# Masked query copies of an attention layer on GpSimd instead of VectorE

## What was changed

An image's two masked copies are one GpSimd operation, a product of the queries and the mask's columns, both broadcast to 2 x 256 elements, not two VectorE operations of 256 elements with a scalar each. In the loop it stands in the same chunk as before, behind GpSimd's keeping of a row tile; the first image's stands behind GpSimd's additions ahead of the loop. The waits and the semaphore that it raises are the same.

```diff
@@ GpSimd
+            def l2_mask(b, u):
+                pool.wait_ge(l2["q"], b + 1)
+                if not isinstance(b, int) or b >= 2:
+                    pool.wait_ge(l2["sc"], 4 * b - 4)
+                pool.tensor_tensor(qm2[:, u, :, :], q2[:, u, :].unsqueeze(1).broadcast_to([P, 2, HW]),
+                                   cst("mask2").unsqueeze(2).broadcast_to([P, 2, HW]), ALU.mult).then_inc(l2["qm"], 1)
+
             def l2_step(*at):
                 row_rs(0, row_tile(at[9]))
                 row_keep(0, row_tile(at[10]))
+                if at[0] is not None and at[0][1] % 4 == 1:
+                    b = 2 * at[0][0] + at[0][1] // 4
+                    if not isinstance(b, int) or b + 1 < B:
+                        l2_mask(b + 1, 1 - at[0][1] // 4)
                 tile = row_tile(at[1])
...
+            l2_mask(0, 0)
             by_chunks(pool, 10, l2_step)
@@ VectorE
-            def l2_mask(b, u):
-                dve.wait_ge(l2["q"], b + 1)
-                if not isinstance(b, int) or b >= 2:
-                    dve.wait_ge(l2["sc"], 4 * b - 4)
-                for v in range(2):
-                    ins = dve.tensor_scalar(qm2[:, u, v, :], q2[:, u, :], cst("mask2")[:, v:v + 1], None, ALU.mult)
-                ins.then_inc(l2["qm"], 1)
-
             def quarter_normed(g):
 
                 dve.wait_ge(ln["aTs"], 2 * g + 2)
                 for b in range(4 * g, 4 * g + 4):
                     image_stats(b)
-                if g == 3:
-                    l2_mask(0, 0)
@@ VectorE, l2_step
                     more = not isinstance(b, int) or b + 1 < B
-                    if s % 4 == 1 and more:
-                        l2_mask(b + 1, 1 - s // 4)
                     dve.wait_ge(l2["sc"], m + 1)
```

## The program it belongs to

```python
def _L2_attn_ref(x, gn_scale, gn_bias, w_qkv, b_qkv, w_proj, b_proj):
    # x: (16, 256, 128); 32 groups, H = 8 heads, d = 16
    h = ((xg - mean) * jax.lax.rsqrt(var + EPS)).reshape(B, N, C)
    h = h * gn_scale + gn_bias
    qkv = (h @ w_qkv + b_qkv).reshape(B, N, H, 3, d)
    q, k, v = (qkv[..., 0, :], qkv[..., 1, :], qkv[..., 2, :])
    scores = jnp.einsum('bnhd,bmhd->bhnm', q, k) * (1.0 / np.sqrt(d)).astype(x.dtype)
    attn = jax.nn.softmax(scores, axis=-1)
    vals = jnp.einsum('bhnm,bmhd->bnhd', attn, v).reshape(B, N, C)
    return vals @ w_proj + b_proj + x
```

## Baseline

| | us |
|---|---|
| median of 3 runs | 1218.72 |
| lowest, highest | 1211.88, 1220.29 |
| profiled execution, its own time | 1208.09 |
| its span in the profile | 1206.3 |
| granted TensorE clock, mean (of full speed) | 0.88 |

### One profiled run, no edit

The page is one execution under the profiler, slowest core; times in us unless marked ns, Lnnn a source line. Parts: engine busy times, 40 slices in busy tenths (PEclk is TensorE's granted clock), DMA queues, the critical chain, the costliest instruction groups (busy, mean ns, idle before and its releaser), DMA issues. The chain is left out here.

```text
span 1206.3 us, 22881 instructions
## 1 busy us (share of the span) xinstructions
PE 860.0 (71%) x7406; PEld 667.8 (55%) x7406; DVE 754.1 (63%) x1693; ACT 634.5 (53%) x1938; POOL 507.4 (42%) x526
## 2 busy tenths in 40 slices
PE   4788767984888888895006562589999999997107
PEld 2555556863666656663003451478878778785106
DVE  6999974657577777775941001656675757564666
ACT  4899974555777777772002110765555555552201
POOL 4888861216011111111016785555555555653010
PEclk9999998995899999997557776699999999998558
DMA  8600000000000000002101335200000000000202
GB/s 261 164 3 0 0 2 1 0 1 1 1 2 2 0 0 0 0 1 82 57 25 47 60 47 107 55 1 1 1 1 0 0 0 0 0 1 10 61 4 72
DMA packets 44510, 32.29 MB, mean 27 GB/s; under 512 B 3102, under 2 KB 41278, under 8 KB 44454
## 3 DMA queue, kind: packets, MB, share of 16 engines
q1 hardware_dynamic: 38567, 27.13, 8.0%
q0 software_dynamic: 5888, 4.46, 2.6%
HBM read 18.57 MB, written 12.88 MB: 26 GB/s over the span
## 5 line engine op out<-in xcount | busy, mean ns | idle before, releaser
L544 POOL TENSOR_TENSOR rrs<-rve,work 128x1 f32<-128x1 f32 x64 | 35.3, 551 | 237.4 <-DVE rve L1198 237.4
L864 ACT ACTIVATE arena<-ps,arena 128x256 f32<-128x256 f32 x256 | 117.9, 477 | 30.5 <-DVE arena L1246 29.7
L942 ACT ACTIVATE arena<-ps,arena 128x256 f32<-128x256 f32 x256 | 117.7, 472 | 28.6 <-DVE arena L1433 14.4
L1920 PEld LDWEIGHTS ps<-arena 128*128 128x128 f32 x1024 | 120.7, 192 | 14.7 <-issue 11.5
L1920 PE MATMUL ps<-arena 128*128 128x128 f32 x1024 | 127.9, 278 | 0.3 <-POOL arena L634 0.3
L1895 PE MATMUL ps<-arena,wdn 128*128 128x256 f32 x512 | 121.2, 380 | 1.2 <-ACT arena L942 1.2
L1895 PEld LDWEIGHTS ps<-arena,wdn 128*128 128x128 f32 x512 | 93.6, 190 | 12.1 <-issue 1.4
L1433 DVE TENSOR_REDUCE arena<-ps 128x4 f32<-128x1024 f32 x64 | 77.7, 1214 | 16.2 <-PE ps L1895 16.2
L933 ACT ACTIVATE wdn<-ps 128x512 f32<-128x512 f32 x64 | 38.2, 598 | 90.7 <-PE ps L1920 90.6
L1246 DVE TENSOR_REDUCE arena<-ps 128x4 f32<-128x1024 f32 x64 | 77.5, 1212 | 1.1 <-PE ps L1748 1.1
L634 POOL TENSOR_TENSOR arena<-wpost,arena 128x512 f32<-128x512 f32 x64 | 66.5, 1039 | 26.4 <-DVE arena L1425 26.4
(11 more groups left out here) (293 smaller groups left out, 2215.8 us busy)
## 6 DMA issues: line engine op xcount, KB each, us to landing
rows_d<-big SPq DMA_DIRECT2D x2, 2048.0 KB, 8.9
big<-sums_d SPq DMA_DIRECT2D x8, 512.0 KB, 7.2
big<-in_x SPq DMA_DIRECT2D x4, 512.0 KB, 9.5
sums_d<-wdn SPq DMA_DIRECT2D x1, 2048.0 KB, 10.7
sums_d<-tt SPq DMA_DIRECT2D x1, 2048.0 KB, 15.6
out<-wdn SPq DMA_DIRECT2D x8, 256.0 KB, 2.1
arena<-in_wup SPq DMA_DIRECT2D x8, 170.5 KB, 2.4
wdn<-in_wdn SPq DMA_DIRECT2D x1, 1360.0 KB
```

The source lines that it names most:

```text
L864: act.activation(p2[:, u, h, :], ps[:, 2 * u + h // 2, (h % 2) * HW:(h % 2 + 1) * HW], ACT.Exp, bias=mx2[:, u, h:h + 1], accum_out=sm2[:, ...
L942: act.activation(p3[:, u, h, :], ps[:, 2 * u + h // 2, (h % 2) * HW:(h % 2 + 1) * HW], ACT.Exp, bias=mx3[:, u, h:h + 1], accum_out=sm3[:, ...
L1920: pe.matmul(ps[:, 4 + kt, t * P:(t + 1) * P], p3[:, pc % 2, t, kt * P:kt * P + P], mix3[:, pc % 2, t, :], start=True, stop=True).then_inc( ...
```

## Measured

Change in run time: -0.77%.

| | before | after |
|---|---|---|
| median of 11 runs, us | 1217.42 | 1208.43 |
| lowest, highest | 1208.79, 1221.08 | 1201.74, 1210.03 |
| profiled execution, its own time | 1208.09 | 1201.74 |
| its span in the profile | 1206.3 | 1199.6 |
| granted TensorE clock, mean | 0.88 | 0.878 |

The ratio is 0.9923, with a 95% interval from 0.9897 to 0.9948: 9.4 us less, between 6.3 and 12.5 (the medians of the table are 9.0 us apart). The forecast was 5.6 us less and 1213 us, in a range from 1205 to 1220.

A forecast was written before the change was run, and what follows sets the result against it. No engine is full; a ring of waits between VectorE and ScalarE sets the third layer's loop pace. 15 images at 0.37 us give 5.6 us, the start 0: 1218.7 - 5.6 = 1213.1 us, range 1205 to 1220.

The forecast's parts named there:

- The mechanism: Third layer's chunk loop, every image's second chunk: mask copies delay the maxima; on GpSimd, about 1.04 us, the mask hides.
- a ring: Third layer's chunk loop: waits from maxima to exponentials to reciprocals to next maxima set the pace; masks delay it.
- The cap by the scores: Second chunk: maxima cannot start before the scores are handed over, about 491.82, so 0.37 of 0.74 us is gained.
- its hand-over: Second chunk: 0.12 us from scores' end to maxima's start, taken from reduction to exponential.
- one image for all: Loop: 0.37 us from one second chunk, taken for all 15 images with a mask inside the loop, 5.6 us.
- the forecast's term: Second chunk of an image: maxima start at 491.82 instead of 492.19, a gain of 0.37 us an image.
- The start: Ahead of the loop: first masks took 3.08 us; VectorE's small normalization operations would be held up instead; 0, within 1 us.
- The strongest way to end slower: Every image: GpSimd mask holds VectorE up for 1.04 us, costing about 10 us, 1229 us; slower by over 1%: 0.04.
- a gain without the cap: Loop: if scores did not bound the reduction, 15 x 0.74 = 11.1 us gained, 1207.6 us.

## Afterwards

### Why the prediction was right, and where its sum was short

**The mechanism was right.** The forecast said that the masks stand in a ring (reciprocals, masks, maxima, exponentials, reciprocals), that GpSimd takes them out of it, and that they hide there. The measured outcome, a ratio of 0.9923 (0.9897 to 0.9948), has this as its main cause: in the middle of the loop the time from an image's first maxima to its second fell from 4.31 to 3.88 us and from 4.27 to 3.85 us. With the two operations left on VectorE and only moved one chunk later, where VectorE waits for the exponentials anyway, the kernel took 1209.19 us against 1217.70 us (ratio 0.9931, 0.9906 to 0.9957), and the same 3.85 to 3.88 us came out. With two more mask operations at the old place the step grew by 0.52 to 0.54 us and the kernel became slower (ratio 1.0119, 1.0061 to 1.0176). VectorE was busy 63% of the kernel before; it is the place in the order of waits that costs, not its load. What is shown by this is about 6 us in the loop; the rest of the 9.4 us is taken up below.

**The cap by the scores was right, its hand-over too long.** The forecast gave 0.37 us an image, since the maxima would soon wait for the scores, with a hand-over of 0.12 us as from VectorE to ScalarE. The maxima do wait for TensorE, 14 times instead of once (5.2 us in sum, 1.1 before), but start 0.05 us after the scores' modelled end (487.43, 487.48): 0.42 to 0.45 us in images 4 to 13. With the mask operations of all later images left out, the maxima still waited 0.30 us for the scores and started 0.48 us after the reciprocal, as with the change; the scores are the next bound. The forecast called no engine in the loop full; TensorE, which writes the scores, was near it, busy for 209.3 of the 236 us from 304 to 540 before and for 214.7 us with the change.

**The step that failed: one image for all.** The forecast multiplied a row from the middle of the loop by 15. In images 1 and 2 the later stages of the software pipeline have no work yet, the scores are written well ahead, and nothing caps the gain. The kernel before, timeline 317.5 to 326 us:

```profile
321.50 0.18 DVE L1238 RECIPROCAL arena<-arena 128x4 f32<-128x4 f32 x1 [1.40 <-ACT arena L864]
...
321.87 0.62 DVE L1161 TENSOR_SCALAR arena<-arena,const 128x256 f32<-128x256 f32 x2 [0.19 <-ACT arena L832]
...
322.40 1.22 DVE L1246 TENSOR_REDUCE arena<-ps 128x4 f32<-128x1024 f32 x1
```

The changed kernel at the same chunk, timeline 316.8 to 324 us:

```profile
317.19 1.13 PE L1748 MATMUL ps<-arena 32*128 32x256 f32 x8
...
320.37 0.18 DVE L1240 RECIPROCAL arena<-arena 128x4 f32<-128x4 f32 x1 [1.40 <-ACT arena L876]
...
320.47 1.19 DVE L1246 TENSOR_REDUCE arena<-ps 128x4 f32<-128x1024 f32 x1
```

The scores were complete at 318.32, 2.15 us ahead of the maxima, which follow the reciprocal by 0.10 us instead of 0.90 us: 0.80 us gained, more than twice the forecast's term. Images 3 and 14 gave 0.48 and 0.49 us, image 0, whose scores are still written at the lower clock (0.50 from 303 to 310 us), waited 0.52 us for them and gave 0.20 us. The 15 places add to 7.0 us where 5.6 us were forecast.

**The start was counted as nothing, within 1 us: right.** VectorE's two masks took 3.08 us beside a GpSimd addition. With the change the hold falls on VectorE's tiny operations (1.09 and 0.98 us for pairs that took 0.25 and 0.26 us before), and the stretch to the first maxima is 0.3 us longer; with only the first image's masks put back on VectorE it is the 9.08 us of before. The Trainium skill's page "SBUF — State Buffer", section "Who interferes with whom", says that the port pair that VectorE and GpSimd share is an exclusive lock, that a VectorE instruction with two SBUF inputs contends for it with a GpSimd instruction that reads SBUF, and that on this chip `tensor_reduce` never contends. The trace agrees: the tiny operations with two SBUF inputs are held up, and the reduction, which reads PSUM, takes 1.22 us beside the 1.04 us GpSimd operation as it did before.

**The strongest way to end slower did not come**, GpSimd holding VectorE up in every image. Beside the mask there runs the reduction (487.48 to 488.70), and GpSimd is done at 488.46, before VectorE needs SBUF operands.

**What the trace gives and takes.** From first to last maxima the loop went from 239.8 to 235.2 us, 4.6 us. Of the 7.0 us, 1.6 us were hidden by a short spell at the lower clock ahead of image 2 (granted clock 0.72 from 320 to 326 us; 4.51 and 3.91 us between maxima, 3.29 and 3.53 us in the kernel with the late masks), and some 0.9 us went in the loop's other steps, most of it at boundaries of two images, which behind images 7, 9 and 11 went from 4.78 to 4.80 us up to 4.88 us, and behind image 5 from 4.79 to 5.12 us. The boundary is as long without any later mask operation and is 4.77 us with the first image's masks on VectorE, so it goes with the first masks' place; the cause is open. Without the spell 6.2 us are gained in the loop, and less the 0.3 us of the start 5.9 us are left. That this comes so near the forecast's 5.6 us is in part luck: its gain at the masks' place was 1.4 us too low, and the 1.2 us lost at boundaries and at the start weren't in its sum. The rest of the 6.7 us between the two profiled executions lies elsewhere: ahead of the third layer's masks they already differ by 1.25 us (295.24 and 293.99 at the last image statistics), and behind the layer by 1.2 us more (5.5 us at the router's softmax, 564.8 and 559.3, and 6.7 us at the end), though the program is the same there.

**The rest of the measured 9.4 us.** The interval of the measured gain, 6.3 to 12.5 us, lies above both the forecast's 5.6 us and the 5.9 us of the trace. The median of 1208.4 us is even nearer to the 1207.6 us that the forecast named for a gain without the cap, but that isn't what happened: at 13 of the 15 places the maxima waited for the scores. Spells at the lower TensorE clock cost up to 6 us each, and the runs' times follow their mean granted clock. In runs at like clocks the difference is smaller than between medians: at 0.870 to 0.873 the changed kernel took 1208.6 us (mean of 9), the kernel before at 0.871 and 0.872 took 1215.6 us (mean of 8 of its 19 runs beside the experiments), 7.0 us apart. That is near the 5.9 us, as these eight runs alone lie between 1213.0 and 1217.7 us. The other part is that 8 of those 19 runs of the kernel before were at 0.867 or less and took 1217.8 to 1225.2 us, while none of the 11 runs of the changed kernel was below 0.870 (3 of 12 with the masks moved later on VectorE were at 0.867, and 1 of 8 with the first image's masks back on VectorE at 0.866). The kernel with doubled masks went the other way, 8 us by its steps and 14.5 us by its ratio (7.4 us at the least), at clocks down to 0.857. That less waiting in the ring makes spells rarer would fit these runs, but it was not isolated. The traces don't bear it out: the one of the kernel before, an execution of 1208.1 us and so faster than any of its timed runs, is the only one with no spell between the loop's first steps and its last maxima. So how much of the gain beyond some 6 us is the change's own, and how much the chance of the clock, stays open.

**What stands before such a spell.** The Trainium skill's page "TensorE: Matmul & The Clock Gate", section "HAM oscillation — how this bites in real kernels", describes a clock that falls when matmuls pause for data. The traces agree in part. Five of the six traces have such falls in the middle of the loop, seven in all, and each stands in a pause of TensorE of 0.8 to 2.2 us or within 2 us behind it, as 0.88 us ahead of the fall at 322 us in the changed kernel and 0.81 us at 375 us with the late masks. But such pauses of 0.8 us and more stand at ten or more places of every loop without a fall, and in the kernel before one of 1.71 us ahead of 324.36 left the clock at 1.00. What makes one of them bring the clock down is open.

### What to carry to other kernels

Read an engine's program order between the wait that ends last and the operation that releases the next engine: what stood there cost time here although the engine was idle for over a third of the kernel, up to the point where the next wait, here for the scores, took over. First look for a slot in the same engine's order where it waits anyway; here that gave as much without a second engine (1209.19 us, and 1208.43 us on GpSimd). And take the price from the loop's first iterations as well as from its middle, since a cap that holds in the full pipeline need not hold while it fills.

### What was not expected of the hardware

One spell at the lower TensorE clock cost 6.2 us, as much as the change gained in the loop. With the late masks the granted clock fell from 1.00 to 0.50 within 2 us, behind a wait of TensorE of 0.81 us, and it stayed down for some 14 us; eight score matmuls took 2.08 us instead of 1.13 us. The same wait of 0.80 to 0.82 us at other images, in the same execution, left the clock as it was. The place isn't fixed either: of the six traces two have the spell at image 5, three at other images, and one has none.
